# Patch halves with tokens innermost, and a 128-partition low half for the last 64 channels

## What was changed

The two patch halves `x_h` and `x_l` change their order in each partition from (token, pixel column) to (pixel column, token). Their writers on ScalarE and GpSimd go on in the order of the patches, so that they now write every element 392 bytes after the one before it, and GpSimd reads `x_h` so too; TensorE reads 98 adjacent fp16 values per weight load. `hnT_bl`, the low half of the last 64 channels, becomes a tile of 128 partitions, whose upper 64 are set to zero once, and its matmul (last line of `channels_product`) takes all 128 partitions of weights.

```diff
--- before.py
+++ after.py
@@ -109,7 +109,7 @@
         wq_b = sb("wq_b", [P, 3 * E], F16)
 
         work = sb("work", [P, 4 * N * JH], F16)
-        x_h, x_l = (work[:, k * 2 * N * JH:(k + 1) * 2 * N * JH].rearrange("p (u t j) -> p u t j", u=2, j=JH)
+        x_h, x_l = (work[:, k * 2 * N * JH:(k + 1) * 2 * N * JH].rearrange("p (u j t) -> p u j t", u=2, j=JH)
                     for k in range(2))
         wp_a = sb("wp_a", [P, E])
         wp_b = sb("wp_b", [EB + 1, E])
@@ -134,7 +134,7 @@
         hnT_ah = sb("hnT_ah", [P, N], F16)
         hnT_al = sb("hnT_al", [P, N], F16)
         hnT_bh = sb("hnT_bh", [P, N], F16)
-        hnT_bl = sb("hnT_bl", [EB, N], F16)
+        hnT_bl = sb("hnT_bl", [P, N], F16)
         ffn_mean = sb("ffn_mean", [P, 2 * B])
         ffn_rstd = sb("ffn_rstd", [P, 2 * B])
 
@@ -474,7 +474,8 @@
                 pool.wait_ge(x_h_ready, n + 1)
 
                 at_least(pool, embed_done, n - 1)
-                pool.tensor_tensor(x_l[0:KX, p, :, :], patches[p][0:KX, :, 0:JH], x_h[0:KX, p, :, :],
+                pool.tensor_tensor(x_l[0:KX, p, :, :].rearrange("p j t -> p t j"), patches[p][0:KX, :, 0:JH],
+                                   x_h[0:KX, p, :, :].rearrange("p j t -> p t j"),
                                    ALU.subtract).then_inc(x_l_ready, 1)
 
             def step1(n, p, i, on):
@@ -528,7 +529,8 @@
                 act.wait_ge(x_ready, n + 1)
 
                 at_least(act, embed_done, n - 1)
-                nc.scalar.activation(x_h[0:KX, p, :, :], patches[p][0:KX, :, 0:JH], ACT.Copy).then_inc(x_h_ready, 1)
+                nc.scalar.activation(x_h[0:KX, p, :, :].rearrange("p j t -> p t j"), patches[p][0:KX, :, 0:JH],
+                                     ACT.Copy).then_inc(x_h_ready, 1)
 
             def high_tokens(bank, ready):
 
@@ -690,6 +692,7 @@
             nc.vector.memset(patches[0][32:64, :, 0:JH], 1.0).then_inc(pads_set, 1)
             nc.vector.memset(wtok_in[32:64, :, :], 0.0).then_inc(pads_set, 1)
             nc.vector.memset(patches[1][32:64, :, 0:JH], 1.0).then_inc(pads_set, 1)
+            nc.vector.memset(hnT_bl[EB:P, :], 0.0)
             nc.vector.memset(eps[:, 0:1], EPS * S_TOK * S_TOK)
             nc.vector.memset(eps[:, 1:3], EPS)
             nc.vector.memset(mean_col[:, :], 1.0 / N)
@@ -815,7 +818,7 @@
             def low_tokens(bank, ready):
                 nc.vector.scalar_tensor_tensor(out=hnT_al[:, :], in0=ps[:, bank, 0:N], scalar=S_HN,
                                                in1=hnT_ah[:, :], op0=ALU.mult, op1=ALU.subtract)
-                nc.vector.scalar_tensor_tensor(out=hnT_bl[:, :], in0=ps[0:EB, bank, 256:256 + N], scalar=S_HN,
+                nc.vector.scalar_tensor_tensor(out=hnT_bl[0:EB, :], in0=ps[0:EB, bank, 256:256 + N], scalar=S_HN,
                                                in1=hnT_bh[0:EB, :], op0=ALU.mult,
                                                op1=ALU.subtract).then_inc(ready, 1)
 
@@ -1128,9 +1131,9 @@
                 o = ps[0:HALF, EMB[p], h * E:(h + 1) * E]
                 half = slice(h * HALF, (h + 1) * HALF)
                 for j in range(JH):
-                    nc.tensor.matmul(o, x_h[0:KX, p, half, j], wtok_h[0:KX, j, :], start=(j == 0), stop=False)
-                    nc.tensor.matmul(o, x_h[0:KX, p, half, j], wtok_l[0:KX, j, :], start=False, stop=False)
-                    last = nc.tensor.matmul(o, x_l[0:KX, p, half, j], wtok_h[0:KX, j, :], start=False,
+                    nc.tensor.matmul(o, x_h[0:KX, p, j, half], wtok_h[0:KX, j, :], start=(j == 0), stop=False)
+                    nc.tensor.matmul(o, x_h[0:KX, p, j, half], wtok_l[0:KX, j, :], start=False, stop=False)
+                    last = nc.tensor.matmul(o, x_l[0:KX, p, j, half], wtok_h[0:KX, j, :], start=False,
                                             stop=(j == JH - 1))
                 if h == 1:
                     last.then_inc(embed_done, 1)
@@ -1151,7 +1154,7 @@
                 nc.tensor.matmul(o, w_high, hnT_al[:, :], start=False, stop=False)
                 nc.tensor.matmul(o, w_low, hnT_ah[:, :], start=False, stop=False)
                 nc.tensor.matmul(o, w_last, hnT_bh[:, :], start=False, stop=False)
-                return nc.tensor.matmul(o, w_last[0:EB], hnT_bl[:, :], start=False, stop=True)
+                return nc.tensor.matmul(o, w_last, hnT_bl[:, :], start=False, stop=True)
 
             def transpose_normalised(m):
                 pe.wait_ge(hn_ready, m + 1)
```

## The program it belongs to

```
p = patches of x                                # (64, 196, 768)
h = layernorm(p @ w_tok + b_tok) * gamma + beta # (64, 196, 192)
n = layernorm(h)
q, k, v = n @ w_qkv                             # 12 heads of 16 channels
# q and k are divided by their norms over the tokens; with k's and q's sums over the tokens:
y = v * q * k / (N + q * sum_k)                 # per channel: only the diagonal is used
h = h + y @ w_proj + b_proj
f = layernorm(h)
mask = top-768 of 3072 features, per image      # a router on the image's mean token
h = h + relu(f @ w_mfc.T * mask) @ w_ffn.T
```

## The kernel as it stood

| | |
|---|---|
| time, median of 3 runs | 1716.8 us (1716.21 to 1717.08) |
| span of the profiled execution | 1715.1 us |
| busy over the span | PE 1573.5 (92%), PEld 1357.3, DVE 1246.7 (73%), ACT 844.7 (49%), POOL 734.5 (43%) |
| stage one, 400 to 700 us (20 images at 15.0 us) | PE 300.0, PEld 270.9, DVE 230.1, ACT 156.8, POOL 103.8; PEclk 0.90 |
| 1000 to 1080 us (the search) | PE 17.0, DVE 63.1, ACT 26.4, POOL 0 |
| stage two, 1300 to 1500 us (22 images at 9.05 us) | PE 200.0, PEld 162.5, DVE 147.5, ACT 105.7, POOL 140.4; PEclk 1.00 |
| weight load of an embedding matmul (L1131, 112x98) | 274 ns, mean of 1024 |
| GpSimd's subtraction (L477, 112x1568) | 3132 ns, mean of 64 |
| ScalarE's high half (L531, 112x1568) | 1503 ns, mean of 64 |
| normalisation of `hn` by `ffn_rstd` (L738, 98x192), stage one | 376 ns, mean of 40 |
| starts of successive down matmuls (L1341 to L1343), stage two | 1399.88, 1399.96, 1400.46, 1400.54, 1400.62, 1400.71 us |

### Profiler output for the unedited kernel

How to read it: one execution, slowest core, us unless ns; L and a number is a source line. 1 busy time by engine, 2 the same in 40 slices (tenths; PEclk the granted TensorE clock), 3 DMA queues, 4 the chain that set the end, 5 groups by cost and what they waited for, 6 DMA issues and landing times.

```text
span 1715.1 us, 40292 instructions
## 1 busy us (share of the span) xinstructions
PE 1573.5 (92%) x13280; PEld 1357.3 (79%) x13280; DVE 1246.7 (73%) x3692; ACT 844.7 (49%) x2389; POOL 734.5 (43%) x630
## 2 busy tenths in 40 slices
PE   4999999999999999999999951169999999999999
PEld 4999898999989898998989731148888888888887
DVE  2677777777777777777777658867777777777774
ACT  4455555555555555555445324225555555555554
POOL 3433333333333333333333100067676666766662
PEclk9998988988989989889889755569999999999999
DMA  8433324233332424233331000045555555555552
GB/s 106 64 50 55 50 42 63 35 56 49 56 49 47 58 35 65 40 56 49 52 53 27 5 1 0 0 119 154 150 147 151 148 148 149 147 150 149 150 147 82
DMA packets 105911, 135.23 MB, mean 79 GB/s; under 512 B 24491, under 2 KB 87349, under 8 KB 105877
## 3 DMA queue, kind: packets, MB, share of 16 engines
q1 hardware_dynamic: 81300, 59.27, 21.1%
q0 software_dynamic: 24576, 75.52, 15.5%
HBM read 120.39 MB, written 14.35 MB: 79 GB/s over the span
## 4 chain that ended last, share of the span: by engine, by line
PE 90%; DVE 5%; issue 2%; ACT 1%; DMA 1%; POOL 1%; DVEq 0%; SPq 0%; POOLq 0%
PE ps L1131 11%; PE ps L1132 11%; PE ps L1133 11%; PE ps L1154 8%; PE ps L1150 8%; PE ps L1314 4%; PE ps L1341 4%; PE ps L1343 4%; PE ps L1342 4%; PE ps L1152 4%; PE ps L1151 4%; PE ps L1153 4%; PE ps L1197 3%; PE ps L1185 3%; PE ps L1186 3%; PE ps L1324 3%
## 5 line engine op out<-in xcount | busy, mean ns | idle before, releaser
L502 POOL DMA_INDIRECT arena<-ffn_table,index x384 | 396.6, 1033 | 323.8 <-DVE index L1049 225.4
L477 POOL TENSOR_TENSOR work<-arena,work 112x1568 f16<-112x1568 f32 x64 | 200.4, 3132 | 486.3 <-ACT work L531 486.3
L1131 PE MATMUL ps<-wtok_h,work 112*98 112x192 f16 x1024 | 363.2, 355 | 24.0 <-POOL work L477 20.9
L1132 PE MATMUL ps<-wtok_l,work 112*98 112x192 f16 x1024 | 362.7, 354 | 0.0
L1133 PE MATMUL ps<-wtok_h,work 112*98 112x192 f16 x1024 | 362.4, 354 | 0.0
L1131 PEld LDWEIGHTS ps<-wtok_h,work 112*98 112x98 f16 x1024 | 280.8, 274 | 25.4 <-issue 20.9
L1132 PEld LDWEIGHTS ps<-wtok_l,work 112*98 112x98 f16 x1024 | 282.7, 276 | 0.0
L1133 PEld LDWEIGHTS ps<-wtok_h,work 112*98 112x98 f16 x1024 | 282.3, 276 | 0.0
L675 ACT ACTIVATE work<-ps 128x392 f16<-128x392 f32 x192 | 95.4, 497 | 266.5 <-PE ps L1154 266.5
L1073 DVE SCALAR_TENSOR_TENSOR work<-ps,work 128x392 f16<-128x392 f32 x192 | 108.7, 566 | 144.8 <-ACT work L675 144.7
L738 DVE TENSOR_SCALAR hn<-resid,mv,rs 98x192 f32 (+1 forms) x128 | 194.8, 1561 | 0.0
(11 more groups left out here) (213 smaller groups left out, 3901.3 us busy)
## 6 DMA issues: line engine op xcount, KB each, us to landing
arena<-in_x_dram SPq DMA_DIRECT2D x192, 196.0 KB, 4.8
out_dram<-final SPq DMA_DIRECT2D x64, 147.0 KB
arena<-ffn_table,index POOLq DMA_INDIRECT x384
ffn_table<-tab_rows SPq DMA_DIRECT2D x32, 144.0 KB, 1.9
wm_in<-in_L_ffn_w_mfc_dram SPq DMA_DIRECT2D x32, 72.0 KB, 2.0
wf_a<-in_L_ffn_w_proj_dram SPq DMA_DIRECT2D x32, 48.0 KB, 1.9
wf_b<-in_L_ffn_w_proj_dram SPq DMA_DIRECT2D x32, 24.0 KB, 2.0
lo_T<-in_L_tok_w_proj_dram SPq DMA_DIRECT2D x2, 288.0 KB
```

The costliest lines, as they stand in the source:

```text
L477: pool.tensor_tensor(x_l[0:KX, p, :, :], patches[p][0:KX, :, 0:JH], x_h[0:KX, p, :, :], ALU.subtract).then_inc(x_l_ready, 1)
L502: pool.indirect_dma_start(gathered[g][:, s, :], None, table, bass.IndirectOffsetOnAxis(index[g % 2][:, s:s + 1], 0)).then_inc(rows_in[g], 16)
L1131: nc.tensor.matmul(o, x_h[0:KX, p, half, j], wtok_h[0:KX, j, :], start=(j == 0), stop=False)
L1132: nc.tensor.matmul(o, x_h[0:KX, p, half, j], wtok_l[0:KX, j, :], start=False, stop=False)
```

## Expected

Stage one was to pass from TensorE to VectorE (11.6 us busy plus waits, weighted period 13.1), stage two to meet GpSimd's gathers (8.0 us per image). 1716.8 - 122 - 67 = 1528, rounded to 1525 us, range 1425 to 1610.

## On the chip

The edit cost 17.6% of the run time.

| | before | after |
|---|---|---|
| time, median | 1716.73 us (1716.21 to 1717.08) | 2017.47 us (2016.86 to 2018.02) |
| ratio | | 1.1756, 95% interval 1.1739 to 1.1773 |
| span of the profiled execution | 1715.1 us | 2015.4 us |
| start of the first gather (stage one and the search lie before it) | 1122.9 us | 1492.0 us |
| from there to the end | 592.2 us | 523.4 us |

The kernel became 17.6% slower. Stage two gained 68.8 us, nearly the forecast, but the part ahead of it lost 369.1 us; together 300.3 us, which is the difference of the spans.

What follows compares the result with a forecast made beforehand.

Steps and rivals of the forecast that it cites:

- TensorE's gain in the embedding: Stage one: with tokens innermost, 48 embedding matmuls per image start every 0.083 us instead of 0.18, 4.65 us less TensorE work.
- the price of the transposed write: Stage one: fp16 writes at a stride of 392 bytes, called the unknown; weighted period 13.1 us, 122 us saved.
- its heavier case: Stage one: GpSimd's subtraction grows by 1 to 1.5 us, VectorE is held longer by as much, period near 14 us.
- The hold of VectorE: Stage one: two normalisations of 1.6 us each, against 0.38 us outside GpSimd's 3.13 us subtraction; the collision stays.
- The strongest way to the other side: Stage one: GpSimd's subtraction doubles to 6.3 us, VectorE held through it, period 16.5 us, time 1746 us; slower had 0.05.
- The 64-partition matmul: Both stages: 128 partitions save 0.19 us per product, 0.95 us per image in stage one, 1.15 in stage two.
- the sum: Whole kernel: 1716.8 less 122 us from stage one and 67 from stage two gives 1528, rounded to 1525 us.
- The forecast period for unchanged writers: Stage one: VectorE busy for 11.6 us per image, with unavoidable waits a period near 12.7 us.

## Review

### Why the prediction was wrong

The measured 2017.5 us lies above the forecast of 1525 us and above its range, on the other side of the time before.

**The main cause.** Each patch half is written in single fp16 values that stand alone, and GpSimd reads the high half so too: ScalarE's write takes 7.12 us instead of 1.50 and GpSimd's subtraction 7.10 instead of 3.13, 4.5 ns per value on both. The two follow one another in the ring of stage one (the engines wait for one another in turn), so that its period went from 14.92 to 20.86 us per image. The part of the execution ahead of stage two grew by 369 us, while stage two gained 69. With the same tiles and the same order in them, but the jumps moved to the reads, ScalarE took 2.86 us and GpSimd 3.93, and the kernel 1554.35 us: 463 us less by that alone. With two values written side by side at every jump they took 1.57 and 3.53 us, and the kernel 1456.3 us; its period was 8.90 us shorter, the two operations together 9.12 us. Turning only GpSimd's or only ScalarE's walk gave 1819.0 and 1752.3 us; the period fell each time by what the engine's operation had become shorter (3.17 for 3.19 us, 4.21 for 4.26).

**TensorE's gain in the embedding: the mechanism was right, and it was worth nothing here.** The forecast was a pitch (from one matmul's start to the next) of 0.083 us instead of 0.18 for loads of adjacent tokens, and that is what the trace shows where the clock is full; at the lower level of the clock it was 0.16 us, which the forecast didn't count. But TensorE was no longer the limit: it waited for the ring, 20.86 us long. With the values written in pairs, and the loads as short, the kernel took 1456.3 us, against 1568.2 with the old layout and the same 128-partition matmul.

**The failed step: the price of the transposed write.** The prediction said that no row prices it and then set 1 to 1.5 us for GpSimd in its heavier case, and nothing at all for ScalarE's write. In the changed kernel it was 4.0 us on GpSimd and 5.6 us on ScalarE. For ScalarE the omission was the worse part: its write precedes the square roots that VectorE waits for, and its end starts GpSimd's subtraction, so that it enters the period in full. When ScalarE alone was made shorter, by 4.26 us, the period fell by 4.21.

The Trainium skill's page "SBUF — State Buffer" (section "Door 1: The DMA port swizzle", its note on cachelines) says that at least two accesses must fall into one 16-byte line for full bandwidth, and that each access to another line pays. The runs fit this: single values 16 or 392 bytes apart pay (7.27 and 7.12 us on ScalarE), pairs hardly do (1.57 us), and fp32 reads 64 bytes apart do (2.86 us). They don't show that the line is what counts, and the note's own reckoning, which has strides up to 8 bf16 free, doesn't hold for these writes if 8 is included: at just that stride, 16 bytes, ScalarE took the 7.27 us. The page's rule gives no size; that a lone fp16 write costs ScalarE about 4.5 ns against 1 ns is from these traces.

**The hold of VectorE: right.** The prediction had VectorE's normalisations held as long as GpSimd's subtraction runs. They grew from 1.6 to 3.7 us each as the subtraction grew from 3.1 to 7.1, and went back to 2.1 us when GpSimd's walk alone was turned and its subtraction took 3.9.

**The strongest way to the other side: the right place, too small.** It had GpSimd's subtraction doubled (6.3 us; it was 7.1), a period of 16.5 us and 1746 us. The kernel in which GpSimd alone scatters took 1752.3 us at a period of 16.65. That it is so near is luck: in it GpSimd was 0.8 us and ScalarE 1.36 us longer than this branch had them, so that the branch's other terms (VectorE's busy time and 1.8 us of waits) were together some 2 us too large. What the branch lacked was ScalarE's 7.1 us.

**The 64-partition matmul: right in stage two, a little small in stage one.** Forecast were 67 us from stage two, down to 8.0 us per image, as GpSimd's gathers need 7.9; it was 68.8 us in the changed kernel, at 7.9 us per image. In stage one TensorE wasn't the limit any more, so that it should have given nothing there; no run takes it out of the changed kernel to show that. Alone, on the kernel before, it took the time to 1568.21 us (ratio 0.9144), of which 80.7 us came ahead of the second stage, where 61 were counted; the granted clock of TensorE in stage one was 0.99 there instead of 0.90.

**Without the scattered writes the sum would have held on the whole.** The forecast period for unchanged writers was 12.7 us; the kernel with values in pairs, whose writes took nearly the old time, had 11.96, and its 1456.3 us lie within the forecast range. That is another kernel than the one forecast.

### What to carry to other kernels

- Before turning a layout for the sake of a reader, price the writer: on ScalarE a 16-bit value written alone, near or far, cost nearly five times one in a row, while two side by side cost next to nothing extra (GpSimd's subtraction grew to 2.3 times and by an eighth). Keep pairs of 16-bit values together, and let the reader step over one: TensorE's weight load at 4 bytes was as short as at 2.
- In a ring of in-order engines an operation can count in full if it precedes what others wait for: here 4.26 us off one took 4.21 us off the period. Read from the timeline which operations lie one behind the other, before judging by shares of busy time: in the changed kernel no engine was over 75% busy, and the period was 40% longer.
- A matmul of 64 partitions in a row of matmuls of 128 cost 0.19 us in its own start and the next one's together. Zeros in the other half removed that at the price of one memset: about 148 us of 1716.

### What the runs showed of the hardware

- **Lone fp16 values.** 112 x 1568 values, written by ScalarE, written and read by GpSimd: ScalarE 7.12 us at a stride of 392 bytes, 7.27 at 16 bytes (with strided fp32 reads), 1.57 in adjacent pairs, 1.50 in a row; GpSimd 7.10, 7.26, 3.53, 3.13. Both engines arrive at the same 4.5 ns per value, though one is twice as fast as the other otherwise. Whether it is the second value in a 4-byte word or the second in a 16-byte line that helps, the runs don't tell: pairs are both. Nor do they tell a lone fp16 write from a lone fp16 read on GpSimd.
- **Strided fp32 reads.** At 64 bytes ScalarE took 2.86 us instead of 1.50 and GpSimd 3.93 instead of 3.13. The Trainium skill's page "GPSIMD Engine Reference" (section "Performance pitfalls for Q7 kernels") has half again for reads over 8 bytes apart, on kernels of one's own on that engine; this tensor operation, in which one of two inputs is read so, grew by a quarter, and the measurement decides.
- **Weight loads.** 98 fp16 columns took 0.276 us at 16 bytes (0.18 us from matmul to matmul), and at 4 or 2 bytes 0.135 to 0.155 us, a mean over both clock levels.
- **The granted clock.** In one image of the changed kernel TensorE rests from 513.6 to 521.9 us; then the clock stands at its lower level of 1.2 GHz (0.50), and the embedding's starts stay 0.16 us apart up to 530.76 and are 0.08 us apart only after that. Three stretches of this image:

```profile
507.00:514.00 7.00, 6.55 (x75) 6.01 (x72) 2.27 (x10) 7.00 (x5) 0.00 (x0) 1.00 0.00 0
514.00:521.50 7.50, 0.00 (x0) 0.00 (x0) 7.19 (x4) 3.02 (x19) 7.09 (x1) 0.71 0.00 0
521.50:528.30 6.80, 4.30 (x17) 3.65 (x18) 6.66 (x29) 2.86 (x7) 2.10 (x2) 0.50 0.18 44
```

The same matmuls at both levels, from the timeline of this kernel: starts 0.16 us apart up to 506.66, and 0.08 from 506.94 on.

```profile
506.34 0.37 PE L1135 MATMUL ps<-wtok_l,work 112*98 112x192 f16 x1
506.50 0.37 PE L1136 MATMUL ps<-wtok_h,work 112*98 112x192 f16 x1
...
507.02 0.25 PE L1134 MATMUL ps<-wtok_h,work 112*98 112x192 f16 x1
507.11 0.25 PE L1135 MATMUL ps<-wtok_l,work 112*98 112x192 f16 x1
```

With tokens 16 bytes apart, and loads of 0.28 us, the pitch was 0.18 us at either level (in the kernel before, 507.5 to 510.5 us at 0.50 and 512 to 516.5 at 1.00).
